# A graph network of six attention passes: message weights in PSUM, one-hot tables built inside the first node phase

### What is the reference?

```python
feat = (x @ W).reshape(n_nodes, H, D)
el = jnp.einsum('nhd,hd->nh', feat, attn_l)
er = jnp.einsum('nhd,hd->nh', feat, attn_r)
e = jax.nn.leaky_relu(el[src] + er[dst], NEG_SLOPE)
m = jax.ops.segment_max(e, dst, num_segments=n_nodes)
ex = jnp.exp(e - m[dst])
denom = jax.ops.segment_sum(ex, dst, num_segments=n_nodes)
alpha = ex / denom[dst]
out = jax.ops.segment_sum(alpha[:, :, None] * feat[src], dst, num_segments=n_nodes)
```

### What does the change do?

VectorE's message products took the weights from the gathered rows in SBUF; now ScalarE writes the exponents a second time, into a PSUM bank of their own (only in passes where VectorE makes messages), and VectorE reads them there. The factor of the accumulator (rho) also moves from SBUF to PSUM, in all passes. Two tiles of logits now share one PSUM bank, which frees the bank for the weights. The function make_onehots is gone: its loads, comparisons and stores are issued in the slots of node phase 0, two groups per tile.

```diff
@@ -373,52 +373,6 @@
-def make_onehots(nc, st, io, sb):
...
@@ -450,13 +404,13 @@
     rounds = (BLOCKS - 1 - first) // NODE_RING
 
     def known(s):
-        fn(lambda lag: Tile(s - lag) if 0 <= s - lag < BLOCKS else None)
+        fn(lambda lag, always=False: Tile(s - lag) if always or 0 <= s - lag < BLOCKS else None)
 
     for s in range(-1, first):
         known(s)
     with eng.Fori(0, rounds) as i:
         for j in range(NODE_RING):
-            fn(lambda lag: Tile(first + j - lag, i))
+            fn(lambda lag, always=False: Tile(first + j - lag, i))
     for s in range(first + rounds * NODE_RING, BLOCKS + last_lag):
         known(s)
 
@@ -500,6 +454,10 @@
             avec = tmp("avec", [P, 2, L.feat])
             hT = tmp("hT", [P, R, 512])
             tb = tmp("tb", [P, R, L.row + L.extra])
+        if n == 0:
+            GE = GROUP * P
+            dst_bcast = tmp("dst_bcast", [P, 2, GE], BF16)
+            flat = tmp("onehot_bytes", [P, 2, GROUP, P], U8)
         split = min(512, L.proj) if L else 0
         if L and L.extra:
             split = L.feat + 2 * L.heads
@@ -527,6 +485,14 @@
         def rows(t):
             return bass.ds(t.no * P, P)
 
+        def groups_at(behind, ahead=0):
+
+            if n != 0:
+                return []
+            t = behind(-ahead, always=True)
+            return [(2 * t.no + p, p, t.no) for p in range(2)
+                    if t.first >= 0 and (not t.known or 2 * t.no + p < GROUPS)]
+
         @blk.sync
         def _(sp):
             def slot(behind):
@@ -542,6 +508,10 @@
                 if t and t.known and t.no == 0:
                     for dst, src in w_loads:
                         sp.dma_start(dst, src).then_inc(st["w_in"].sem, 16)
+                for g, p, _ in groups_at(behind, 1):
+                    sp.wait_ge(*st["oh_used"].at(g - 1))
+                    sp.dma_start(dst_bcast[:, p, :], io["dst_local"][bass.ds(g * GE, GE)].partition_broadcast(
+                        P)).then_inc(st[f"oh_in{p}"].sem, 16)
                 t = behind(last + 1)
                 if t and stores:
                     sp.wait_ge(*st["pre_done"].at(t.no + 1))
@@ -795,6 +765,14 @@
                 t = behind(0)
                 if t and t.known and t.no == 0 and not joined:
                     weights()
+                for g, p, k in groups_at(behind):
+                    dve.wait_ge(*st[f"oh_out{p}"].at(16 * k))
+                    v.tensor_tensor(flat[:, p, :, :], sb["iota"][:, :].unsqueeze(1).to_broadcast([P, GROUP, P]),
+                                    sb["dst_in_block"][:, bass.ds(g * GROUP, GROUP)].unsqueeze(2).to_broadcast(
+                                        [P, GROUP, P]), ALU.is_equal).then_inc(st["oh_flat"].sem, 1)
+                    dve.wait_ge(*st[f"oh_in{p}"].at(16 * (k + 1)))
+                    v.tensor_scalar(sb["onehot_T"][:, bass.ds(g * GE, GE)], dst_bcast[:, p, :], sb["lane"][:, 0:1],
+                                    None, ALU.is_equal).then_inc(st["oh_used"].sem, 1)
 
             slots_of_nodes(slot, dve, n)
 
@@ -857,9 +835,16 @@
                         nc.scalar.activation(sb["el_own"][:, bass.ds(t.no * H, H)], ps[:, F:F + H], ACT.Copy)
                     nc.scalar.activation(sb["er"][:, bass.ds(t.no * H, H)], ps[:, F + H:F + 2 * H],
                                          ACT.Copy).then_inc(st["table_sb"].sem, 1)
+                for g, p, _ in groups_at(behind):
+                    act.wait_ge(*st["oh_flat"].at(g + 1))
+                    act.dma_start(io["onehot"][bass.ds(g * P, P), :],
+                                  flat[:, p, :, :].rearrange("p s d -> p (s d)")).then_inc(st[f"oh_out{p}"].sem, 16)
 
             if L or joined:
                 slots_of_nodes(slot, act, n)
+            if n == 0:
+                for p in range(2):
+                    act.wait_ge(*st[f"oh_out{p}"].at(16 * ((GROUPS + 1 - p) // 2)))
 
         if L:
             @blk.tensor
@@ -946,23 +931,22 @@
         logit = tmp("logit", [P, 2 * R8 + H])
         diff = tmp("diff", [P, R8])
         drop = tmp("drop", [P, 2, H])
-        rho = tmp("rho", [P, H])
-        ps_el_all = c.enter_context(nc.psum_tensor(f"e{n}_ps_el", [P, 512], F32))
+        ps_logits = c.enter_context(nc.psum_tensor(f"e{n}_ps_logits", [P, 512], F32))
+        ps_weights = c.enter_context(nc.psum_tensor(f"e{n}_ps_weights", [P, 512], F32))[:, 0:R8]
         ps_sum = [c.enter_context(nc.psum_tensor(f"e{n}_ps_sum{b}", [P, 2048 // sum_bufs], F32))
                   for b in range(sum_bufs)]
-        ps_er_all = c.enter_context(nc.psum_tensor(f"e{n}_ps_er", [P, 512], F32))
         ps_chain = c.enter_context(nc.psum_tensor(f"e{n}_ps_chain", [P, 512], F32))
         ps_rho_all = c.enter_context(nc.psum_tensor(f"e{n}_ps_rho", [P, 512], F32))
-        ps_el = ps_el_all[0:R8, 0:P]
-        ps_el_turned = ps_el_all[0:EL_COLUMNS, 0:P]
-        ps_er = ps_er_all[:, 0:GROUP * 3 * H].rearrange("p (s h c) -> p s h c", h=H, c=3)
+        ps_el = ps_logits[0:R8, 0:P]
+        ps_el_turned = ps_logits[0:EL_COLUMNS, 0:P]
+        ps_er = ps_logits[:, P:P + GROUP * 3 * H].rearrange("p (s h c) -> p s h c", h=H, c=3)
         ps_top = ps_chain[:, 0:R8]
         ps_carry = ps_chain[:, R8:R8 + H]
         ps_ends_all = ps_chain[:, 128:128 + 2 * GROUP + 1]
         ps_ends = ps_ends_all[0:H, :]
         ps_links_all = ps_chain[:, 160:160 + 2 * GROUP]
         ps_links = ps_links_all[0:R8, :]
-        ps_rho = ps_rho_all[:, 0:H]
+        ps_rho, rho = ps_rho_all[:, 0:H], ps_rho_all[:, 64:64 + H]
         of_tile, far, of_head = (sb["pick"][0:R8, 0:GROUP], sb["pick"][0:R8, GROUP:3 * GROUP],
                                  sb["pick"][0:R8, 3 * GROUP:3 * GROUP + P])
         blk = c.enter_context(nc.Block())
@@ -1094,7 +1078,7 @@
                 v.drain()
                 v.scalar_tensor_tensor(logit[:, :], logit[:, :], L.slope, logit[:, :], ALU.mult, ALU.max)
                 v.drain()
-                dve.wait_ge(*st["weights"].at(u))
+                dve.wait_ge(*st["weights_ps" if dve_steps else "weights"].at(u))
                 v.tensor_tensor(diff[:, :], logit[:, 0:R8], logit[:, R8:2 * R8],
                                 ALU.subtract).then_inc(st["diff"].sem, 1)
                 if c.at_least(2):
@@ -1107,9 +1091,10 @@
                 R = rows[r]
                 for s in range(first, last):
                     if s in dve_steps:
-                        dve.wait_ge(*st["weights"].at(u + 1))
+                        dve.wait_ge(*st["weights_ps"].at(u + 1))
                         v.tensor_tensor(per_head(R[:, s, 0:F], H), per_head(R[:, s, 0:F], H),
-                                        R[:, s, F:F + H].unsqueeze(2).to_broadcast([P, H, D]), ALU.mult).then_inc(
+                                        ps_weights[:, s:R8:GROUP].unsqueeze(2).to_broadcast([P, H, D]),
+                                        ALU.mult).then_inc(
                                             st["message"].sem, 1)
 
             def rescale(u, block):
@@ -1118,8 +1103,8 @@
                     dve.wait_ge(*st["added"].at(GROUP_UNITS * u))
                 A = sb["acc"][:, bass.ds(block * CW, CW)]
                 v.tensor_tensor(per_head(A[:, 0:F], H), per_head(A[:, 0:F], H),
-                                rho[:, :].unsqueeze(2).to_broadcast([P, H, D]), ALU.mult)
-                v.tensor_tensor(A[:, F:F + H], A[:, F:F + H], rho[:, :], ALU.mult)
+                                rho.unsqueeze(2).to_broadcast([P, H, D]), ALU.mult)
+                v.tensor_tensor(A[:, F:F + H], A[:, F:F + H], rho, ALU.mult)
                 v.drain()
 
             def add(u, k, block):
@@ -1209,6 +1194,7 @@
                 pe.wait_ge(*st["onehot"].at(count))
                 pe.wait_ge(*st["exponents"].at(count))
                 pe.wait_ge(*st["rho"].at(count - 1))
+                pe.wait_ge(*st["added"].at(GROUP_UNITS * (count - 2) + 1))
                 nc.tensor.matmul(ps_rho, onehot[0:1, q, 0, :], drop[0:1, q, :], start=True, stop=True).then_inc(
                     st["rho_ps"].sem, 1)
 
@@ -1287,7 +1273,7 @@
                 def scale_of_sums():
                     act.wait_ge(*st["rho_ps"].at(g - 1))
                     act.wait_ge(*st["added"].at(GROUP_UNITS * (g - 3) + 1))
-                    nc.scalar.activation(rho[:, :], ps_rho, ACT.Exp,
+                    nc.scalar.activation(rho, ps_rho, ACT.Exp,
                                          scale=sb["goes_on"][:, bass.ds(g - 2, 1)]).then_inc(st["rho"].sem, 1)
 
                 if not c.at_least(1):
@@ -1298,6 +1284,10 @@
                     nc.scalar.activation(R[:, :, F:F + H].rearrange("p s h -> p h s"),
                                          diff[:, :].rearrange("p (h s) -> p h s", s=GROUP), ACT.Exp).then_inc(
                                              st["weights"].sem, 1)
+                    if dve_steps:
+
+                        act.wait_ge(*st["message"].at(len(dve_steps) * (g - 1)))
```

(5 more changed lines are left out.)

### Where does the old version spend its time?

How to read it: one execution, slowest core, us unless ns; L and a number is a source line. 1 busy time by engine, 2 the same in 40 slices (tenths; PEclk the granted TensorE clock), 3 DMA queues, 4 the chain that set the end, 5 groups by cost and what they waited for, 6 DMA issues and landing times. The chain is left out here.

```text
span 4493.7 us, 77826 instructions
## 1 busy us (share of the span) xinstructions
PE 3503.5 (78%) x15162; PEld 2499.1 (56%) x15163; DVE 2852.0 (63%) x9332; ACT 2523.0 (56%) x7448; POOL 2783.9 (62%) x2900
## 2 busy tenths in 40 slices
PE   0058988856988996889876989875999996588884
PEld 0035656534666675666654666653766665466663
DVE  7756666676887875444444545457777777545445
ACT  0046676636888885555543555532777773355552
POOL 0057777536777752777744777733777771477772
PEclk9977677777999997777677667768999998777776
DMA  4554444336777752444436444436777773444444
GB/s 172 161 150 120 119 121 121 101 120 194 205 204 204 205 158 73 119 119 119 118 103 177 119 118 120 118 106 195 206 205 207 204 206 89 105 120 119 119 119 130
DMA packets 330842, 650.24 MB, mean 145 GB/s; under 512 B 70969, under 2 KB 199322, under 8 KB 330202
## 3 DMA queue, kind: packets, MB, share of 16 engines
q0 software_dynamic: 155168, 467.51, 38.4%
q1 hardware_dynamic: 165344, 172.72, 12.7%
q10 hardware_dynamic: 10202, 8.69, 0.6%
HBM read 590.86 MB, written 57.78 MB: 144 GB/s over the span
## 5 line engine op out<-in xcount | busy, mean ns | idle before, releaser
L1009 POOL DMA_INDIRECT e_rows<-dram_rows_table,src_of x2640 | 2669.1, 1011 | 1092.5 <-issue 708.3
L1231 PE MATMUL e_ps_sum<-e_rows,e_onehot 128*128 128x260 f32 (+3 forms) x7040 | 2323.2, 473 | 35.4 <-DVE acc L1130 20.1
L1231 PEld LDWEIGHTS e_ps_sum<-e_rows,e_onehot 128*128 128x128 f32 x7040 | 1484.7, 228 | 318.8 <-issue 55.5
L1306 ACT ACTIVATE e_rows<-e_rows 128x64 f32<-128x64 f32 (+3 forms) x5500 | 1612.1, 377 | 0.2
L1278 ACT ACTIVATE e_onehot_T<-onehot_nodes 128x1024 bf16 (+1 forms) x330 | 348.6, 1056 | 1127.2 <-PE e_ps_er L1202 1070.6
L1130 DVE TENSOR_TENSOR acc<-acc,e_ps_sum 128x520 f32 (+3 forms) x1320 | 672.5, 509 | 276.0 <-PE e_ps_sum L1231 129.4
L1049 DVE TENSOR_TENSOR_SCAN e_ps_el<-e_pens,e_ps_el 8x128 f32<-8x128 bf16 (+2 forms) x330 | 138.0, 418 | 400.6 <-PE e_ps_el L1192 400.6
L1313 ACT ACTIVATE e_onehot<-e_bytes_in 128x1024 f32<-128x1024 uint8 x330 | 345.2, 1046 | 41.6 <-PE e_ps_sum L1231 41.5
L874 PE MATMUL n_ps_hT<-ident,n_h 128*128 128x128 f32 x400 | 80.7, 307 | 344.6 <-DVE n_h L592 279.0
L1111 DVE TENSOR_TENSOR e_rows<-e_rows 128x512 f32<-128x512 f32 (+1 forms) x660 | 346.5, 561 | 0.0
L809 POOL TENSOR_TENSOR n_small<-n_small,eps 128x1 f32<-128x1 f32 x125 | 35.4, 283 | 454.7 <-DVE n_small L586 353.4
(11 more groups left out here) (161 smaller groups left out, 3448.1 us busy)
## 6 DMA issues: line engine op xcount, KB each, us to landing
e_rows<-dram_rows_table,src_of POOLq DMA_INDIRECT x2640
e_bytes_in<-dram_onehot SPq DMA_DIRECT2D x330, 128.0 KB
e_pens<-dram_pen SPq DMA_DIRECT2D x1265, 8.0 KB
dst_bcast<-dram_dst_local SPq DMA_DIRECT2D x55, 256.0 KB, 3.8
ea_in<-in_edge_attr SPq DMA_DIRECT2D x4, 3136.0 KB, 11.1
dram_rows_table<-n_tb SPq DMA_DIRECT2D x75, 128.5 KB, 2.6
dram_x_mid<-n_x_out SPq DMA_DIRECT2D x75, 128.0 KB, 2.1
n_in_x<-dram_x_mid SPq DMA_DIRECT2D x75, 128.0 KB, 2.5
```

What stands on the lines that cost most here:

```text
L1009: nc.gpsimd.indirect_dma_start(out=rows[r][:, s, 0:L.row], out_offset=None, in_=io[f"rows{n}"][:, :], in_offset=bass.IndirectOffsetOnAxis( ...
L1231: mm = nc.tensor.matmul(ps_sum[k % sum_bufs][:, 512 * h:512 * h + HALF], onehot[:, q, s, :], rows[r][:, s, HALF * h:HALF * (h + 1)], start ...
L1306: m = nc.scalar.activation(R[:, s, h * D:(h + 1) * D], R[:, s, h * D:(h + 1) * D], ACT.Copy, scale=R[:, s, F + h:F + h + 1])
```

### How long did it take before?

| stretch, what runs | length | PE busy | DVE busy | ACT busy | POOL busy (instructions) | granted PE clock |
|---|---|---|---|---|---|---|
| 480 to 600, pass 0 | 120 | 107.12 | 83.79 | 85.57 | 92.58 (91) | 0.71 |
| 2000 to 2200, pass 2 | 200 | 180.92 | 97.29 | 109.40 | 151.55 (160) | 0.69 |

### What did the forecast say?

GpSimd's gathers, stalled by VectorE's SBUF products, were taken to bound passes 0, 1 and 4. Passes save 27 + 44 + 33 = 104 us, the merge 40: 4488 - 104 - 40 = 4344 us, between 4285 and 4400.

### Faster or slower?

Change in run time: -3.4%.

The kernel takes 4338.92 us after the change (median of four runs, 4325.97 to 4343.25), against 4489.38 us for the kernel before on the same chip. The ratio is 0.9655, 95% interval 0.9639 to 0.9672. The span of the profiled execution falls from 4493.7 to 4341.5 us, by 152.2 us.

The account below looks back on a forecast made before the run.

Parts of the forecast that it names:

- the mechanism: Passes 0, 1 and 4: GpSimd's gathers set the pace; one starting beside two SBUF products lasts 2.04 us, otherwise 0.95.
- 27 us for pass 0: Pass 0: 10.55 us per group falls to 10.05 once the products no longer stall gathers; 27 us over 55 groups.
- 44 for pass 1: Pass 1: 11.35 us per group falls to 10.55, with TensorE at 10.2 and ScalarE at 10.0 plus some 0.3; 44 us.
- 33 for pass 4: Pass 4: 11.0 us per group falls to 10.4, with TensorE working 10.1 us per group; 33 us.
- merged phase: One-hot work inside node phase 0: VectorE's 131 us and a few waits remain, TensorE's work hides beneath; about 40 us less.
- The products are not faster: VectorE's message products: a product stays as long with PSUM input, 0.64 us per product.
- The step that was too simple: Passes 0, 1 and 4: their difference from pass 2's 10.0 us per group is a stall of gathers beside SBUF products.
- The strongest way to the other side: Second exponent makes ScalarE and TensorE wait: pass 1 +52 us, pass 4 +55, some 4528 us in all; slower 0.03.

### Why was the prediction right?

**The size and the main cause.** The forecast was 4344 us, 144 less than before; measured were 4338.92 us, about 150 less (4489.38 before). It named the mechanism that the runs bear out: in the passes where VectorE makes messages (0, 1 and 4), GpSimd's gathers set the pace and VectorE's products hold them up. The main cause is that a gather which starts while VectorE works on an operation with both inputs in SBUF does not end before 0.82 us after that operation has. With such products added in a pass where nobody needs them, the pass rose from 10.0 to 10.66 us per group, with a mean gather of 1031 ns; the same products with one input in PSUM left another pass at 10.01 us and 947 ns. With products and rescaling both back in SBUF, and all else of the change left in, the kernel took 4441.77 us: about 103 of the 150 us hang on where these two operations read.

The Trainium skill states in "SBUF — State Buffer", section "Who interferes with whom", that a VectorE instruction with two SBUF inputs contends with a GpSimd instruction that reads SBUF, and not with one that only writes it. The runs agree that the second SBUF input decides (1031 against 947 ns). The same section of the Trainium skill reports a probe in which a tensor_tensor, the operation that these products are, did not stall transfers; these gathers it does stall, up to 2.04 us in place of 0.95, and the measurement decides. What the gather reads or writes at the moment it is held, no run here shows.

**The passes, one by one.** The forecast took 27 us for pass 0, 44 for pass 1 and 33 for pass 4, 104 in all. Between first and last gather they gave 34.9, 41.8 and 41.0 us, and the three passes without messages another 3.9. The forecast times per group were 10.05, 10.55 and 10.4; measured were 10.02, 10.60 and 10.30. Pass 0's saving was set low because it started from a window at 10.55 us per group where the whole pass had 10.65. In pass 4 both ends were off a little: 11.0 to 10.4 in the forecast, 11.04 to 10.30 measured. That the total came out within 6 us is part luck: about 18 us more than forecast from the passes stand against 2 less from the merged phase and 7.4 that are given back behind the passes, which the forecast had at nothing.

**The products are not faster.** The forecast left their length alone. Two take 1.27 us from either memory; the gain of the passes lies in GpSimd's gathers.

**The merged phase.** The forecast was 40 us; pass 0 begins 38 us earlier. VectorE's comparisons keep their 1.22 and 0.75 us each, TensorE's work of the node phase runs beneath them, and the waits for the loads shrink from 28.8 to 3.9 us.

**The step that was too simple.** The prediction took the whole difference off passes 0, 1 and 4 as the stall of the products, and priced the move of the products and that of the factor together. If the products had a fixed price, putting them back to SBUF alone would cost the 118 us that the three passes gained. With the products put back and the factor left in PSUM the kernel took 4365.07 us, 26 us more: pass 0 went back to 10.56 us per group, pass 1 stayed at 10.60. With the factor alone moved to PSUM in the kernel before, it took 4405.79 us: passes 1 and 4 fell from 11.36 and 11.04 to 10.58 and 10.33, although the products still read SBUF; pass 0 stayed at 10.64. With the products in PSUM and the factor in SBUF (and the one-hot phase by itself) it took 4376.26 us, and passes 1 and 4 were as fast as with both moved. So in these two passes either move brings nearly all of the gain, and the gains don't add up.

The timelines show how. With both operations in SBUF, VectorE waits for its rows and nearly every group has a gather that starts early in a pair of products: 1.34 us of stall per group in pass 1. Of the 74.0 us in that pass, 64.5 stand with gathers that end 0.80 to 0.85 us after a product, and 5.7 with those that end so after the rescaling. With the rescaling out of the way the products' 64.5 us fall to 26.9: the pairs begin later against the gathers, and the next gather meets only their end. The 0.6 us per group that are left cost no time, since this pass takes 10.6 us without any stall, too. They fill GpSimd's room to the end (199.6 of 200 us in pass 1 with the products put back, against 187.3 with both moved). Pass 0 has no such room (10.0 us is GpSimd's own time), so it needs the products in PSUM: 10.56 us per group with them in SBUF, 10.02 without. Why the rescaling, one operation of 0.69 us per group, is enough to keep the pairs in the bad order, and why the stall that is left just fills the room, is not shown.

**The feared second exponent.** The strongest way to the other side was ScalarE's longer chain, at 12.3 us per group in pass 1. The pass runs at 10.60. The second exponent takes 0.27 us, and ScalarE is busy for 189.44 of 200 us. The forecast's reason for 10.55 us, TensorE and ScalarE nearly full, gave the right number, but it isn't shown to be the cause: with a quarter of ScalarE's messages given to VectorE the pass rose to 11.04 us, with ScalarE busy for 148.78 and TensorE for 184.00 of 200 us. So VectorE's order counts as well; what sets 10.60 us was not taken apart.

### What carries over to other kernels?

Where GpSimd issues gathers back to back, compare the same gather with and without a VectorE operation beside it, and see whether the long ones end a fixed time after that operation (here 0.82 us). If they do, move one input of the operation to PSUM; nothing about the operation itself gets faster, so look for the gain on the queue of gathers. And don't price a stall by the count of its causes: where the other engines would need longer than the queue's own time anyway, part of it is free, and removing any one of the causes may bring nearly all the gain, so undo the parts one at a time before saying which one paid.

### What did the runs show of the hardware that was not expected?

The stall hangs on the order within 0.1 us, and on what VectorE does at the moment of the gather's start. A gather that started 0.05 us ahead of a pair of SBUF products, under an addition of PSUM to SBUF, kept 0.95 us; one that started 0.05 us after a pair's start took 2.04 us; one that started 0.02 us ahead of a pair, under a short scan that reads two tiles in SBUF, took 2.11 us.

A gather can get away between two products that follow each other without a gap. Of the added products in SBUF, 12 pairs met a gather 0.45 to 0.49 us after their start; these gathers took 1.01 to 1.05 us and ended 0.82 us after the first product. Others that started in the first product were held until 0.82 us after the second. What decides between the two, no run shows.

The order of gathers and products settles differently with the same products. In pass 4 of the kernel with only the factor moved, the excess of the gathers over 0.95 us sums to 16.6 us, against 57.1 before, of which 4.5 us stand with the rescaling.

In node phase 0 of the kernel after, TensorE's projections of 272 columns take 657 to 662 ns, all but the last. It isn't the one-hot work beside them that makes them long: in the kernel before, where that work is over, the first 8 take 657 ns too, and those behind them 393. The group of projections there from 234 to 239.3 us and then from 239.3 to 250:

```profile
L887 PE MATMUL n_ps_proj<-n_wx,n_hT 128*128 128x272 f32 x8 | 4.0, 657 | 0.0
...
L887 PE MATMUL n_ps_proj<-n_wx,n_hT 128*128 128x272 f32 x25 | 6.9, 393 | 0.0
```

The granted clock is 1.00 in these stretches and in the phase of the kernel after, so it doesn't show the step. TensorE was busy for 4.80 of the 5.3 us ahead of the step, and for 56.71 of 120 us (110 to 230) in the kernel after, where the step doesn't come. TensorE spends 82.7 us of that phase waiting for VectorE, so the longer projections cost little or nothing there.
